# Value products of two consecutive key blocks issued together in a fused attention kernel

## What was changed

TensorE's program alone changes. Where the index of item n within its group is even, its value products are not issued at step n; at step n + 1, with an odd index, those of item n and of item n + 1 are issued one after the other. The last item of each group has an even index and is issued alone, with the denominators behind it as before. Of 36 items in a quad 32 are so joined in 16 pairs, 128 pairs in all.

```diff
                     for r in rounds_at(n, 2):
                         maxima(r)
-                    if n >= 0:
+                    if n >= 0 and (n in GROUP_END or (n % NI - FIRST[ITEMS[n % NI][0]]) % 2):
+                        if (n % NI - FIRST[ITEMS[n % NI][0]]) % 2:
+                            weighted(n - 1)
                         weighted(n)
                     if n in GROUP_END:
                         denominators(n)
```

## The program it belongs to

```python
xn = _layernorm(x)                                   # x: (2, 2048, 512) f32
# attention (its own layer norm with gain and bias ahead of Q, K, V)
scores = jnp.einsum('bhqd,bhkd->bhqk', Q, K) / jnp.sqrt(jnp.float32(D_HEAD))
scores = jnp.where(causal, scores, -jnp.inf)
AV = jnp.einsum('bhqk,bhkd->bhqd', jax.nn.softmax(scores, axis=-1), V)
s = AV.swapaxes(-2, -3).reshape(X.shape) @ Wo + bo
# feed-forward, hidden width 1280
h = jnp.square(jax.nn.relu(xn @ ternarize_weight(w_fc).T))
g = _silu(h @ ternarize_weight(w_proj).T)
return x + s * g
```

## Where the time went without the edit

| | |
|---|---|
| Time, median of 3 (lowest to highest) | 1918.81 us (1917.68 to 1920.81) |
| Profiled execution, its time and its span | 1921.41 us, 1919.6 us |
| TensorE busy, share of the span | 1688.9 us, 88% |
| VectorE busy | 1111.6 us, 58% |
| GpSimd busy | 1088.9 us, 57% |
| ScalarE busy | 890.2 us, 46% |
| Mean granted TensorE clock | 0.965 of full |

### One profiled run, no edit

One profiled execution on the slowest core, in us unless ns is written; L12 is line 12 of the kernel. 1 busy time (PEld: TensorE's weight loads), 2 busy tenths in 40 slices (PEclk: granted clock), 3 DMA queues, 4 the chain that ended last, 5 costly groups with the idle time before them and its releaser, 6 DMA issues. The chain is left out here.

```text
span 1919.6 us, 29690 instructions
## 1 busy us (share of the span) xinstructions
PE 1688.9 (88%) x11372; PEld 782.3 (41%) x11372; DVE 1111.6 (58%) x1947; ACT 890.2 (46%) x1341; POOL 1088.9 (57%) x561
## 2 busy tenths in 40 slices
PE   5699998768989998998999899989989998997687
PEld 4555554323334343434444343434334343433233
DVE  6544443457656765766666666656666765750244
ACT  3433332124554564556455555546554564566100
POOL 1223322025693778477466937665693778479454
PEclk9899999879999999999999999999999999998899
DMA  7145445170003100210300031022003100010488
GB/s 246 51 139 181 131 148 153 47 187 26 26 17 83 37 21 31 77 40 12 97 31 26 23 78 36 21 56 75 26 17 83 36 21 23 12 34 6 138 301 279
DMA packets 124480, 147.54 MB, mean 77 GB/s; under 512 B 11328, under 2 KB 90688, under 8 KB 124352
## 3 DMA queue, kind: packets, MB, share of 16 engines
q1 hardware_dynamic: 124352, 145.79, 24.8%
HBM read 86.78 MB, written 58.72 MB: 76 GB/s over the span
## 5 line engine op out<-in xcount | busy, mean ns | idle before, releaser
L369 DVE TENSOR_REDUCE mx<-mx_ps 128x1 f32<-128x512 f32 (+2 forms) x1232 | 713.4, 604 | 371.7 <-PE mx_ps L361 240.3
L1051 ACT ACTIVATE w<-st_ps 128x1024 f32<-128x1024 f32 (+1 forms) x576 | 560.0, 976 | 491.4 <-PE st_ps L910 281.5
L1122 POOL TENSOR_TENSOR acc<-acc,w 128x2048 f32<-128x2048 f32 x144 | 652.2, 4529 | 26.6 <-ACT w L1051 21.0
L361 PE MATMUL mx_ps<-kb,qc 96*128 96x512 f16 (+2 forms) x1232 | 404.9, 357 | 94.8 <-DVE mx L369 64.9
L910 PE MATMUL st_ps<-qc,kb 98*128 98x512 f16 (+3 forms) x1280 | 356.3, 353 | 31.2 <-ACT w L1051 31.2
L1128 POOL TENSOR_TENSOR s_tl<-q,s_hd 128x256 f16<-128x256 f32 x160 | 107.8, 674 | 422.8 <-ACT s_hd L1077 422.8
L945 PE MATMUL o_ps<-w,vq 128*32 128x512 f32 (+3 forms) x2560 | 296.4, 545 | 0.0
L361 PEld LDWEIGHTS mx_ps<-kb,qc 96*128 96x128 f16 x1232 | 109.1, 97 | 420.4 <-DVE mx L369 303.0
L979 PE MATMUL ff_ps<-xf,fc_T 128*128 128x256 f16 x1280 | 195.3, 277 | 0.0
L910 PEld LDWEIGHTS st_ps<-qc,kb 98*128 98x128 f16 x1280 | 122.4, 99 | 109.9 <-ACT w L1051 37.7
L979 PEld LDWEIGHTS ff_ps<-xf,fc_T 128*128 128x128 f16 x1280 | 123.0, 99 | 58.8 <-issue 3.1
(11 more groups left out here) (139 smaller groups left out, 1903.6 us busy)
## 6 DMA issues: line engine op xcount, KB each, us to landing
xin<-in_L_attn_X SPq DMA_DIRECT2D x8, 1024.0 KB, 6.8
qk_split<-qk_head SPq DMA_DIRECT2D x64, 128.0 KB
qk_split<-qk_tail SPq DMA_DIRECT2D x64, 128.0 KB
v_split<-v SPq DMA_DIRECT2D x32, 256.0 KB, 5.3
qc<-qk_split SPq DMA_DIRECT2D x32, 256.0 KB, 3.8
kb<-qk_split SPq DMA_DIRECT2D x8, 1024.0 KB, 8.2
vq<-v_split SPq DMA_DIRECT2D x8, 1024.0 KB, 11.9
xf<-xf_split SPq DMA_DIRECT2D x16, 512.0 KB, 3.7
```

The lines of the kernel that those rows point to most:

```text
L361: last = nc.tensor.matmul(bank[:, 0:w], q[0:96, h, i * P:(i + 1) * P], k[0:96, h, 0:w], start=True, stop=c != g)
L369: return nc.vector.tensor_reduce(mx[:, g % 2, c, JT * h + i:JT * h + i + 1], bank[:, 0:w], AX.X, ALU.max)
L1051: nc.scalar.activation(w32[:, n % W_RING, two, 0:cols], st_ps[:, two, 0:cols], ACT.Exp, scale=SCALE).then_inc(s_exp, 1)
L1122: nc.gpsimd.tensor_tensor(acc[:, k % 2], first, w32[:, n % W_RING], ALU.add).then_inc(s_add, 1)
```

## On the chip

The edit cost 1.6% of the run time.

| | before | after |
|---|---|---|
| Time, median (lowest to highest) | 1919.0 us (1917.68 to 1920.81) | 1948.57 us (1945.28 to 1954.9) |
| Ratio, 95% interval | | 1.0157 (1.0129 to 1.0185) |
| Profiled execution, its time and span | 1921.41 us, 1919.6 us | 1954.9 us, 1953.1 us |
| TensorE busy | 1688.9 us | 1678.1 us |
| Mean granted TensorE clock | 0.965 | 0.966 |

The change costs 29.6 us. The profiled execution of after is the slowest of its four, so the two spans differ by 33.5 us. The granted clock is the same in the two profiled executions; the other three of after have 0.969 to 0.970 and take 1945.28 to 1949.91 us.

A forecast was written before the change was run, and what follows sets the result against it. TensorE, 88% busy, was taken to set the pace across the attention stage. Joins -30, added bank waits +68 and absorbed ScalarE waits -16 gave +22 us: 1941 us, range 1919 to 1962; slower 0.81, same 0.08, faster 0.11.

The forecast's parts named there:

- bare rounds wait for a bank: At steps without the block, the third round waits for VectorE to empty a bank: 0.57 us at some 120 steps, +68 us.
- The saving of the joins: TensorE's value-product blocks: 128 fewer entries and exits at 0.23 us each save 30 us.
- Nothing wins the waits back at the next step: The longer block at the next step regains none of the added waits, since one block already empties both banks.
- the waits for ScalarE that the slower TensorE should absorb: TensorE's once-a-quad waits on ScalarE's weights, 20.7 us: GpSimd and ScalarE catch up, absorbing say 16 us.
- The strongest way to the other side: New waits partly old VectorE waits moved, 0.2 us net per step, 24 us; joins win, near 1908 us; faster given 0.11.
- late release of weights and sums: Rival from the experiments: even items' value products, a step later, release buffers later and hold up ScalarE; no chance given.

## Afterwards

### Why the prediction was right, and which term was off

**The time and the direction were right.** The prediction was 1941 us, 22 us slower, in a range of 1919 to 1962 us; measured were 1948.57 us, 29.6 us slower (ratio 1.0157, 1.0129 to 1.0185).

**The main cause: bare rounds wait for a bank.** The change takes the 1.00 us block of value products out from between the rounds at 128 steps, and three or four rounds then share two banks with nothing between them. The third starts 1.17 us after the first and not 0.43 us. From start to start TensorE lost 68.7 us more ahead of rounds than before; the prediction had 68 us, from 120 steps at 0.57 us, read off the 0.42 us between a matmul and its reduction and the 0.69 us of the reduction. The close match is in part luck: the trace has 111 added waits at 0.62 us on average, fewer and longer; 0.06 us of the length pass between a reduction's end and the matmul that it releases. With only the place of the blocks changed, nothing joined and nothing later, the kernel took 1965.05 us, and 62.2 us of the loss were there. With the change kept and a slice of the feed-forward laid between the rounds instead, it took 1925.33 us. With reductions of 16 columns (0.17 us each) the loss from the change ahead of rounds fell to 25.3 us; the change still cost 14.0 us there, since longer waits for ScalarE (8.2 us) and more time at a granted clock of 1.2 GHz (14.4 us) came up.

**The saving of the joins: right.** 128 fewer entries and exits were to save 30 us at 0.23 us each; the blocks lost 33.4 us less, 0.26 us for each join. About 28 us of it (0.22 us a join) is saved at full clock; 5.6 us is time at 1.2 GHz that fell on a block before and on other matmuls after. An entry costs 0.10 us and an exit mostly 0.12 us beyond the streaming. The prediction called the matmul ahead of the block one of the scores; it is a round of the row maxima, which has the same 512 columns, so the sum stands. The Trainium skill ("TensorEngine Tiling (Array Packing)", Key Properties) says that a change of tiling mode drains TensorE; the blocks are 128x32 tiles between matmuls of all 128 columns, and the trace agrees in that a change costs: inside a run of such tiles of different matrices the step from one to the next adds next to nothing (0.86 us for eight fp32 matmuls that stream in 0.853 us), and it is the ends of a block that cost. The blocks also change from f16 to fp32 at the same places, and no run here parts the two.

**Nothing wins the waits back at the next step: right.** The longer block there is followed by the same wait as a single one, 0.57 us behind two rounds, first before, then after:

```profile
1005.92 1.07 PE L945 MATMUL o_ps<-w,vq 128*32 128x512 f32 x8
1006.92 0.60 PE L361 MATMUL mx_ps<-kb,qc 96*128 96x512 f16 x2
1008.10 0.39 PE L361 MATMUL mx_ps<-kb,qc 96*128 96x512 f16 x1 [0.57 <-DVE mx L369]
```

```profile
1020.43 1.92 PE L945 MATMUL o_ps<-w,vq 128*32 128x512 f32 x16
1022.29 0.61 PE L361 MATMUL mx_ps<-kb,qc 96*128 96x512 f16 x2
1023.47 0.39 PE L361 MATMUL mx_ps<-kb,qc 96*128 96x512 f16 x1 [0.57 <-DVE mx L369]
```

**The term that was mis-sized: the waits for ScalarE that the slower TensorE should absorb.** The prediction took 16 of 20.7 us; measured were 3.4 us from start to start (4.2 us in the rows of waits). That is nearly the whole difference of 12.7 us between the forecast +22 us and the +34.7 us of the profiled execution. The wait comes once in each of seven quads, and shrank from 2.95 to 2.07 us, 6.1 us in all; 1.9 us came on in the last quad. TensorE before and after, and ahead of each the row of ScalarE that it waited behind:

```profile
556.90 0.63 ACT L1064 ACTIVATE o_hl<-o 128x512 f16<-128x512 f32 x1 [6.02 <-POOL o L1133]
```

```profile
558.50 1.03 PE L910 MATMUL st_ps<-qc,kb 98*128 98x512 f16 x2 [2.95 <-ACT w L1051]
```

```profile
559.82 0.63 ACT L1066 ACTIVATE o_hl<-o 128x512 f16<-128x512 f32 x1 [5.38 <-POOL o L1135]
```

```profile
561.42 0.60 PE L910 MATMUL st_ps<-qc,kb 98*128 98x512 f16 x2 [2.07 <-ACT w L1053]
```

ScalarE stands behind GpSimd there, and GpSimd's own timeline before says since when:

```profile
534.52 0.67 POOL L1128 TENSOR_TENSOR s_tl<-q,s_hd 128x256 f16<-128x256 f32 x1 [2.54 <-ACT s_hd L1077]
535.14 4.53 POOL L1122 TENSOR_TENSOR acc<-acc,w 128x2048 f32<-128x2048 f32 x1
...
555.61 1.26 POOL L1133 TENSOR_TENSOR o<-o,den 128x512 f32<-128x512 f32 x1
```

GpSimd waited last at 534.52 us and then worked without a gap. So only what TensorE loses in the 24 us up to 558.50 us is hidden, not what it loses over a quad of some 170 us: with two or three bare steps in it, at a net loss of 0.3 us each, that is about the 0.9 us that the wait lost (an estimate from these rows). In the last quad the wait even grew, from 10.5 to 11.2 us.

**A term that the prediction did not have: the clock.** In all seven quads, before and after, the granted clock dropped to 1.2 GHz behind that wait, so a wait shortened to 2.07 us gave nothing back there (20.2 and 21.1 us). With only the place of the blocks changed the wait was 1.34 us, the clock dropped behind it in two quads, and 12.2 us came back. The change stopped short of that in the profiled execution, at 0.966 of the clock and 1954.9 us; its three others, at 0.969 to 0.970, took 1945.28 to 1949.91 us.

**The strongest way to the other side did not come.** It had old waits moved and not new ones added. The waits on row maxima went from 64.9 us in 144 places to 116.4 us in 260 over the whole execution.

**A rival, late release of weights and sums, is ruled out as the main cause.** ScalarE waited for value products only when it copied them out, 2.6 us before and 3.4 us after:

```profile
ACT o L1060 <- PE o_ps L945: 3.4, 8, 1.6
```

And the kernel in which only the place of the blocks changed, so that nothing is released later, lost 62.2 us ahead of rounds. What may be left to the rival is 1.9 us in the last quad: a wait grown from 10.5 to 11.2 us and two new ones of 0.67 and 0.56 us, which that kernel does not have.

### What to carry to other kernels

A block that waits for nobody may still be needed where it stands: it is the time in which another engine empties the buffers of the work around it. Before it is moved or joined, count what is left between two uses of the same buffer; here 0.43 us were left against 1.17 us, 111 times, to save 0.26 us at each of 128 joins. If the join is wanted, other work must take its place, and then the waits behind the other engines (here for ScalarE, which stood behind GpSimd) come up. Read the granted clock too before a difference of a few microseconds is put down to waits: here it moved kernels by up to 14 us. A wait that a slower engine should absorb is worth only what is lost since the waiting chain last stood idle, which is read off the idle times of the engine at its far end.

### What the hardware showed that was not expected

A wait shows in a row only from the modelled end of the matmul ahead: 0.57 us of 0.74 us lost, so 111 added waits hide some 17 us in busy time (68.7 us lost, 51.2 us idle). TensorE was even 10.8 us less busy in the slower kernel, since the joined blocks shed more than that.

A wait of TensorE costs more than its own length where the clock drops behind it. Behind the waits of 2.07 us and more the granted clock dropped to 1.2 GHz every time, behind those of 1.32 to 1.36 us in 4 of 14 places, behind those of 1.42 to 1.44 us in all seven, and behind those of 0.61 to 0.65 us never. So the slower kernels can have the higher clock: 0.975 where only the place of the blocks changed, 0.965 before.
